# Layer 1 of a two-layer gated transformer: 14 of the 16 bias products on GpSimd instead of nine

## The chip, the cores and the metric

The kernel runs on the eight cores of one Trainium2 chip. Each core does one of the eight sequences of the batch by itself, and no data passes between cores. The metric is the device time of the slowest core in microseconds (us). Engines are called by the names of the profile: PE is TensorE, DVE is VectorE, ACT is ScalarE, POOL is GpSimd, SP is SyncE.

## The reference, cut to what matters

For each sequence (256 tokens of 128 features, 16 heads of 8 features each):

```
x = x + tanh(g) * causal_attention(layernorm(x), ctx, ctx)           # layer 0
x = x + tanh(g) * fp8_linear(layernorm(x))
q, k, v = layernorm(x) @ wq, ctx @ wk, ctx @ wv                       # layer 1
scores  = q k^T + bias[h, t, s]                # bias depends on s - t and the head only
attn    = softmax(scores) @ v
x = x + tanh(g) * (attn @ wo)
x = x + tanh(g) * mixture_of_8_experts(layernorm(x))                  # top 2, softmax gates
```

The change concerns the bias of layer 1 alone. The kernel never adds it to the scores. It computes exp(q k^T - max) and multiplies it by exp(bias), which it holds in SBUF as the table `ebias`. The bias product is therefore one elementwise product for each head, over 128 partitions and 2 x 256 columns of float32.

## The kernel before, in words

Everything of a core lies in SBUF, and each engine runs one instruction stream written by hand, with semaphores between them. For the attention of layer 1 the order of the work on all engines comes from one table, `order_of_layer1`. It gives each item a due time and sorts by it, and each engine walks that list and does its own items.

For each head `h` of layer 1 the items are:

- `first`: PE makes the scores with queries on the partitions, into a bank of `pS` or `pX` (L948), and DVE takes the negated row maxima from it (L697, `qx<-pS` or `qx<-pX`).
- `max` and `stack`, for a pair of heads: PE turns the maxima (L969), and ACT copies them to SBUF (`qB`, L352).
- `second`: PE makes the scores again with keys on the partitions, less the maxima (L979 and L981, `pE`), and ACT writes their exponentials to `probs` (L365).
- `bias`: the product of `probs` with `ebias`, in place, by POOL (L569) or by DVE (L826). `DVE_HEADS` says which heads DVE takes. Both engines wait for the semaphore `exp1` to reach `h + 1`. A POOL product raises `pmp1`, a DVE product `pmv1`.
- `values`, for a group of four heads, in two halves: PE multiplies `probs` with the values (L1010). Ahead of it PE waits until `pmp1` and `pmv1` have counted all products of the heads of that group and of the groups before it.
- `out`, `turn` and `heads`: the sums are copied out of PSUM (by ACT for the groups 0 and 1, by DVE at L702 for the groups 2 and 3), turned by PE (L1022) and divided by the sums of the exponentials (DVE, L711 and L714), once for the first two groups and once for the last two.

`probs` has room for three groups, so that the exponentials of group 3 wait for the values of group 0. PE takes its items strictly in the order of the list. There `values` of group 0 stands ahead of `first` of head 14, `values` of group 1 ahead of `second` of head 12, and `values` of groups 2 and 3 behind `second` of head 15.

Behind the attention come the projection by `wo`, the layernorm, the gates and the experts, as a chain of PE, DVE, ACT and POOL (L1150 to L1178 on PE). The table `ebias` was loaded long before.

Of the kernel before, what the change touches and what calls it, by code (L numbers as in the profile page):

```python
# [36 lines left out]
UNITS0 = 3 * NG  # L37
PIECES = 4
W = NT * S - P
DVE_HEADS = (2, 5, 8, 10, 12, 14, 15)  # L40


def on_diagonal(n):
# [51 lines left out]
def order_of_layer1():  # L95
# [42 lines left out]
    s0=UNITS0, max0=UNITS0, B0t=NP, B0v=NP, st0=H, exp0=H, pm0=H, av0=NG, ocv0=NG, oT0=NG,  # L138
    s1=H, max1=H, B1t=NP, B1a=NP, st1=H, exp1=H, pmp1=H - len(DVE_HEADS), pmv1=len(DVE_HEADS), av1=NG, oc1=2, ocv1=2, oT1=NG,
    v0c=1, k1p=1, k1c=1, v1p=1, v1c=1, rd0=4, at0=4, x1=2, x1b=2, b8g=1,  # L140
# [6 lines left out]
def gated_two_layer_kernel(nc, x, ctx_n, ctx_t, g_x, g_f, w8, w8s, b8, wq, wk, wv, wo, rel, wg, w1, w3,  # L147
# [7 lines left out]
    with ExitStack() as ctx:  # L155
# [336 lines left out]
        def _(pool):  # L492
# [71 lines left out]
            for item in ORDER1:  # L564
                if item[0] == "bias" and item[1] not in DVE_HEADS:
                    h = item[1]
# [27 lines left out]
        def _(dve):  # L594
# [109 lines left out]
            def heads_out(layer, last):  # L704

                hs = slice(HG * EARLY, H) if last else slice(0, HG * EARLY)
                n = hs.stop - hs.start
                dve.wait_ge(sems[f"oT{layer}"], NG if last else EARLY)
                ot = [pX[c][:, :].rearrange("p (h r) -> p h r", h=H)[:, hs, :] for c in range(NT)]
                for c in range(NT):  # L710
                    v.reciprocal(rd[layer][:, c, hs], ot[c][:, :, DH]).then_inc(sems[f"rd{layer}"], 1)  # L711
                for c in range(NT):
                    dve.wait_ge(sems[f"rd{layer}"], c + 1 + (NT if last else 0))
                    v.tensor_tensor(at[layer][:, c, :].rearrange("p (h e) -> p h e", h=H)[:, hs, :], ot[c][:, :, 0:DH],  # L714
                                    rd[layer][:, c, hs].unsqueeze(2).to_broadcast([P, n, DH]), ALU.mult).then_inc(sems[f"at{layer}"], 1)
# [94 lines left out]
            for item in ORDER1:  # L810
# [6 lines left out]
                elif item[0] == "heads":  # L817
                    heads_out(1, item[1])
                elif item[0] == "bias" and item[1] in DVE_HEADS:
                    h = item[1]  # L820
# [79 lines left out]
        def _(pe):  # L900
# [85 lines left out]
            def values(layer, g, kb):  # L986

                if kb == 0:
# [8 lines left out]
                    if layer:  # L997
                        in_group = [sum(h <= HG * g + HG - 1 and (h in DVE_HEADS) == dve for h in range(H)) for dve in (False, True)]
                        pe.wait_ge(sems["pmp1"], in_group[0])
# [228 lines left out]
```

## Time and profile before

| what | value |
|---|---|
| median of 2 runs | 77.5 us (77.49 to 77.51) |
| time of the profiled execution | 77.51 us |
| span of its slowest core (core 5), first to last instruction | 75.8 us |
| spans of the eight cores | 74.9 to 75.8 us |
| busy share of the span: PE, DVE, ACT, POOL | 82%, 83%, 62%, 48% |
| granted TensorE clock, mean of each core | 0.999 to 1.000 |
| attention of layer 1 on core 5 | from about 40 to 61.6 us of the span |

The time of an execution is a little longer than the span, here by 1.7 us, since it holds what lies ahead of the first instruction and behind the last. All times of the rows below are microseconds from the start of core 5's span. Busy shares are averages over stages that are bound by different engines, so the stage that a change touches has to be read by itself.

### The profile page before, as it was taken

Reading aid. Unit: us, or ns where it says so; the run is one execution under the profiler, and the core shown is the slowest. Engines: PE = TensorE matmul, PEld = TensorE weight load, DVE = VectorE, ACT = ScalarE, POOL = GpSimd, SP = SyncE. Lnnn points to the kernel's source line nnn. Section 1 sums busy time; section 2 is a strip of 40 time slices with the busy share of each in tenths; the row PEclk is TensorE's granted clock in tenths of the full one; section 3 lists DMA queues with packets and bytes.
Section 4 is the critical chain, followed back from the end, with each engine's and each line's share of the span. In section 5 each row is a group of like instructions: output and inputs, shape, how many; then the busy total and the mean of one; then the engine's idle time right before and its main releaser. Section 6 shows DMA issues by size and latency. Waiting matters only on the chain.

```text
span 75.8 us, 1548 instructions; the slowest of 8 cores (74.9 to 75.8 us)
## 1 busy us (share of the span) xinstructions
PE 62.5 (82%) x508; PEld 35.2 (47%) x508; DVE 63.0 (83%) x180; ACT 47.0 (62%) x106; POOL 36.7 (48%) x65
## 2 busy tenths in 40 slices
PE   2993979897889989998978798695975779999970
PEld 1332835665534656273845453442341358444450
DVE  5568789999999657997597999999999746799980
ACT  3416797499965999984438289649890011495900
POOL 6874183044656770610300069999994000639900
PEclk9999999999999999999999999999999999999999
DMA  0851597403979999600000000000000000000002
GB/s 0 186 131 15 119 243 189 117 1 42 213 128 248 201 227 401 219 6 0 0 0 0 0 9 4 0 0 0 0 0 0 0 0 9 0 0 0 4 0 69
DMA packets 6728, 5.27 MB, mean 70 GB/s; under 512 B 1040, under 2 KB 6672, under 8 KB 6720
## 3 DMA queue, kind: packets, MB, share of 16 engines
q1 hardware_dynamic: 6448, 5.04, 28.5%
q10 hardware_dynamic: 272, 0.13, 0.6%
q8 instruction: 4, 0.07, 0.4%
q14 instruction: 4, 0.03, 0.2%
HBM read 5.01 MB, written 0.16 MB: 68 GB/s over the span
## 4 chain that ended last, share of the span: by engine, by line
PE 41%; DVE 26%; ACT 19%; DMA 5%; issue 4%; POOL 1%; ACTq 0%; DVEq 0%
ACT kS L352 9%; DVE probs L826 9%; DVE qx L697 8%; PE pO L1010 6%; ACT probs L365 6%; DMA ctxn<-ctx_n 5%; PE pS L1170 4%; PE pE L979 3%; PE pO L1178 3%; PE pX L1170 2%; PE pE L1170 2%; PE pE L1109 1%; PE pE L917 1%; PE pS L948 1%; PE pX L1094 1%
## 5 line engine op out<-in xcount | busy, mean ns | idle before, releaser
L365 ACT ACTIVATE probs<-pE 128x384 f32<-128x384 f32 (+1 forms) x32 | 16.9, 549 | 5.7 <-PE pE L981 2.8
L569 POOL TENSOR_TENSOR probs<-probs,ebias 128x512 f32<-128x512 f32 x9 | 13.3, 1508 | 7.2 <-ACT probs L365 7.1
L697 DVE TENSOR_REDUCE qx<-pS 128x2 bf16<-128x512 f32 (+1 forms) x19 | 12.7, 689 | 0.7 <-PE pS L948 0.6
L550 POOL TENSOR_SCALAR_AFFINE_SELECT probs<-probs 128x256 f32<-128x256 f32 x16 | 6.8, 432 | 8.1 <-ACT probs L365 7.7
L979 PE MATMUL pE<-qB,kS 128*128 128x256 bf16 x32 | 8.5, 276 | 1.5 <-ACT probs L365 1.0
L1010 PE MATMUL pO<-probs,vals 128*9 128x256 f32 (+1 forms) x128 | 8.3, 354 | 1.5 <-DVE probs L826 1.2
L826 DVE TENSOR_TENSOR probs<-probs,ebias 128x512 f32<-128x512 f32 x7 | 8.7, 1265 | 0.0
L524 POOL TENSOR_TENSOR rs<-rs,minus_half 128x2 f32<-128x2 f32 x3 | 2.3, 751 | 8.6 <-DVE rs L615 8.6
L697 DVE TENSOR_REDUCE qx<-pX 128x2 bf16<-128x512 f32 x9 | 6.2, 688 | 0.0
L979 PEld LDWEIGHTS pE<-qB,kS 128*128 128x128 bf16 x32 | 3.1, 96 | 5.8 <-ACT probs L365 3.6
L1059 PE MATMUL pS<-blank 128*128 128x512 bf16 x12 | 4.4, 543 | 1.4 <-POOL blank L497 1.4
L969 PE MATMUL pX<-idb,qx 128*128 128x128 bf16 x32 | 4.4, 220 | 0.8 <-ACT qB L352 0.5
L948 PE MATMUL pS<-kS,qA 128*128 128x256 bf16 x22 | 4.1, 275 | 1.3 <-DVE qx L697 1.1
L352 ACT ACTIVATE kS<-pE 64x512 bf16<-64x512 bf16 x8 | 4.7, 590 | 0.6 <-PE pE L917 0.5
L1010 PEld LDWEIGHTS pO<-probs,vals 128*9 128x9 f32 x128 | 2.4, 89 | 4.7 <-issue 3.8
L981 PE MATMUL pE<-qB,kS 128*128 128x256 bf16 x16 | 4.4, 272 | 0.0
L469 ACT ACTIVATE th<-pS,rh 128x512 f32<-128x512 f32 x3 | 2.1, 687 | 3.4 <-POOL rh L524 2.4
L524 POOL TENSOR_TENSOR rh<-rh,minus_half 128x2 f32<-128x2 f32 x1 | 0.7, 689 | 7.1 <-DVE rh L618 7.1
L969 PEld LDWEIGHTS pX<-idb,qx 128*128 128x128 bf16 x32 | 2.5, 97 | 2.4 <-ACT qB L352 1.6
L352 ACT ACTIVATE qB<-pX 128x256 bf16<-128x256 bf16 x8 | 3.1, 385 | 0.9 <-PE pX L969 0.9
L1055 PE MATMUL pE<-blank 128*128 128x256 bf16 x26 | 3.5, 273 | 0.0
L702 DVE COPY o<-pO 128x256 f32<-128x256 f32 x6 | 2.5, 420 | 1.1 <-PE pO L1010 0.9
(223 smaller groups left out, 156.5 us busy)
## 6 DMA issues: line engine op xcount, KB each, us to landing
ebias<-bias_by_distance SPq DMA_DIRECT2D x4, 768.0 KB, 12.1
w_s<-w SPq DMA_DIRECT2D x2, 512.0 KB, 7.5
ctxn<-ctx_n ACTq DMA_DIRECT2D x1, 128.0 KB, 3.6
x_s<-x SPq DMA_DIRECT2D x1, 128.0 KB, 3.4
ctxt<-ctx_t SPq DMA_DIRECT2D x1, 128.0 KB, 3.6
out<-y SPq DMA_DIRECT2D x2, 64.0 KB, 1.6
wk_s<-wk SPq DMA_DIRECT2D x1, 64.0 KB, 3.8
wv_s<-wv SPq DMA_DIRECT2D x1, 64.0 KB, 3.5
```

What stands on the lines that cost most here:

```text
L352: nc.scalar.activation(dst, src, ACT.Copy).then_inc(sems[sem], 1)
L365: nc.scalar.activation(probs[layer][:, g % PB, j, :], pE[h % 2][:, 0:n], ACT.Exp, scale=1.0 if layer else SCALE).then_inc(sems[f"exp{layer ...
L550: pool.affine_select(out=pu, in_=pu, compare_op=ALU.is_ge, fill=0.0, base=0, pattern=[[0, NT], [1, P]], channel_multiplier=-1).then_inc(se ...
L569: pool.tensor_tensor(pu, pu, bias_of(h), ALU.mult).then_inc(sems["pmp1"], 1)
L697: v.tensor_reduce(dst, pS[n % 3][:, :].rearrange("p (n k) -> p n k", k=width), AX.X, ALU.max, negate=True).then_inc(sems[f"max{layer}"], 1)
L826: v.tensor_tensor(pu, pu, bias_of(h), ALU.mult).then_inc(sems["pmv1"], 1)
L948: last = mm(dst[:, c * S:(c + 1) * S], q[:, c * P:(c + 1) * P], k, start=True, stop=True)
L969: last = tr(dst[:, c * P:(c + 1) * P], qx[layer][:, n:n + 2, :, :].rearrange("p h s e -> p (h s e)"), idb[:, :])
L979: mm(dst[:, 0:S], k[:, 0:P], q, start=True, stop=True)
L981: last = mm(dst[:, S:2 * S], k[:, P:S], q, start=True, stop=True)
L1010: last = mm(dst, vals[layer][:, kb, HG * g + j, :], src, start=(kb == 0), stop=(kb == NT - 1), skip_group_check=True)
L1170: mm(bank[:, :], x3T[:, c * P:(c + 1) * P], w[:, cols], start=True, stop=True).then_inc(sems[sem], 1)
```

## The change

One line changes. In layer 1, DVE keeps the bias products of the heads 13 and 15, and POOL takes the other fourteen. The counts that the semaphores `pmp1` and `pmv1` are compared with are computed from `DVE_HEADS`, so they follow.

```diff
-DVE_HEADS = (2, 5, 8, 10, 12, 14, 15)
+DVE_HEADS = (13, 15)
```

Head 13 moves from POOL to DVE, and the heads 2, 5, 8, 10, 12 and 14 move from DVE to POOL.

On DVE this is the difference in the attention of layer 1, behind the maxima of the first nine heads (`qx` are the maxima, `probs` the exponentials):

```order
 L697 TENSOR_REDUCE qx<-pX 128x2
-L826 TENSOR_TENSOR probs<-probs,ebias 128x512
+L697 TENSOR_REDUCE qx<-pS 128x2 x2
+L697 TENSOR_REDUCE qx<-pX 128x2
 L697 TENSOR_REDUCE qx<-pS 128x2 x2
 L697 TENSOR_REDUCE qx<-pX 128x2
 L697 TENSOR_REDUCE qx<-pS 128x2
-L826 TENSOR_TENSOR probs<-probs,ebias 128x512
-L697 TENSOR_REDUCE qx<-pS 128x2
-L697 TENSOR_REDUCE qx<-pX 128x2
-L697 TENSOR_REDUCE qx<-pS 128x2
-L826 TENSOR_TENSOR probs<-probs,ebias 128x512 x5
+L826 TENSOR_TENSOR probs<-probs,ebias 128x512 x2
 L702 COPY o<-pO 128x256
```

All sixteen maxima now stand together. Before, two products stood among them and five behind; now two stand behind them.

On POOL this is the difference between the last root of the layernorm ahead of the attention (`rs`) and the one behind it (`rh`):

```order
 L524 TENSOR_TENSOR rs<-rs,minus_half 128x2
-L569 TENSOR_TENSOR probs<-probs,ebias 128x512 x9
+L569 TENSOR_TENSOR probs<-probs,ebias 128x512 x14
 L524 TENSOR_TENSOR rh<-rh,minus_half 128x2
```

Nothing else on POOL moves, and the five more products stand in front of the root `rh`.

PE's instructions keep their order. What changes is what the values (`pO`) wait for. These are the values of group 3 in both kernels' difference, behind the turns of the groups 0 and 1:

```order
 L1022 MATMUL pX<-idf,o 128x128
-L1010 MATMUL pO<-probs,vals 9x256 [waits pmv1,pmp1,oc1]
+L1010 MATMUL pO<-probs,vals 9x256 [waits pmp1,oc1]
 L1010 MATMUL pO<-probs,vals 9x256 x7
 L1010 MATMUL pO<-probs,vals 9x256 [waits pmv1,pmp1,oc1]
```

The first of these rows is group 2, which no longer waits for DVE at all. The last is group 3, which still waits for both engines, now for fourteen products of POOL and two of DVE.

## Rows read from the trace of the kernel before

**Rows 1.** The page: its heading and its part 1.
```profile
span 75.8 us, 1548 instructions; the slowest of 8 cores (74.9 to 75.8 us)
PE 62.5 (82%) x508; PEld 35.2 (47%) x508; DVE 63.0 (83%) x180; ACT 47.0 (62%) x106; POOL 36.7 (48%) x65
```

**Rows 2.** The chain of waits: start us, us, engine, output, line; layer 1's attention.
```profile
40.74 5.16 DVE qx L697 x9
...
53.29 5.62 DVE probs L826 x4
58.91 0.14 issue
59.04 1.09 PE pO L1010 x16
60.13 0.02 issue
60.15 0.44 DVE o L702
```

**Rows 3.** Timeline of POOL, one product each: start us, us, instruction [idle before <-releaser].
```profile
44.32 1.27 POOL L569 TENSOR_TENSOR probs<-probs,ebias 128x512 f32<-128x512 f32 x1 [7.07 <-ACT probs L365]
45.54 1.27 POOL L569 TENSOR_TENSOR probs<-probs,ebias 128x512 f32<-128x512 f32 x1
46.76 1.72 POOL L569 TENSOR_TENSOR probs<-probs,ebias 128x512 f32<-128x512 f32 x1
48.45 1.27 POOL L569 TENSOR_TENSOR probs<-probs,ebias 128x512 f32<-128x512 f32 x1
49.67 1.81 POOL L569 TENSOR_TENSOR probs<-probs,ebias 128x512 f32<-128x512 f32 x1
51.44 1.26 POOL L569 TENSOR_TENSOR probs<-probs,ebias 128x512 f32<-128x512 f32 x1
52.84 1.55 POOL L569 TENSOR_TENSOR probs<-probs,ebias 128x512 f32<-128x512 f32 x1
54.35 1.71 POOL L569 TENSOR_TENSOR probs<-probs,ebias 128x512 f32<-128x512 f32 x1
56.02 1.72 POOL L569 TENSOR_TENSOR probs<-probs,ebias 128x512 f32<-128x512 f32 x1
```

**Rows 4.** Timeline of DVE, one product each.
```profile
46.13 1.23 DVE L826 TENSOR_TENSOR probs<-probs,ebias 128x512 f32<-128x512 f32 x1
49.68 0.67 DVE L826 TENSOR_TENSOR probs<-probs,ebias 128x512 f32<-128x512 f32 x1
...
54.92 1.69 DVE L826 TENSOR_TENSOR probs<-probs,ebias 128x512 f32<-128x512 f32 x1
56.53 1.76 DVE L826 TENSOR_TENSOR probs<-probs,ebias 128x512 f32<-128x512 f32 x1
58.22 0.68 DVE L826 TENSOR_TENSOR probs<-probs,ebias 128x512 f32<-128x512 f32 x1
```

**Rows 5.** Timeline of ACT: exponentials of heads 0; 8; 9 and 10; 13, 14 and 15.
```profile
43.58 0.60 ACT L365 ACTIVATE probs<-pE 128x512 f32<-128x512 f32 x1 [0.56 <-PE pE L981]
...
51.13 0.60 ACT L365 ACTIVATE probs<-pE 128x512 f32<-128x512 f32 x1 [0.98 <-PE pE L981]
...
52.15 1.11 ACT L365 ACTIVATE probs<-pE 128x512 f32<-128x512 f32 x2
...
55.32 1.70 ACT L365 ACTIVATE probs<-pE 128x512 f32<-128x512 f32 x3
```

**Rows 6.** Layer 0: the last mask on POOL, and PE's values that waited for it.
```profile
26.41 0.41 POOL L550 TENSOR_SCALAR_AFFINE_SELECT probs<-probs 128x256 f32<-128x256 f32 x1 [0.20 <-ACT probs L365]
...
26.96 0.84 PE L1010 MATMUL pO<-probs,vals 128*9 128x256 f32 x16 [0.26 <-POOL probs L550]
```

**Rows 7.** Busy time by stretch: stretch, PE, PEld, DVE, ACT, POOL, granted clock, DMA share, GB/s.
```profile
58.00:62.00 4.00, 2.67 (x26) 1.54 (x26) 2.76 (x12) 0.00 (x0) 0.00 (x0) 1.00 0.00 0
```

**Rows 8.** Two lines' matmuls of 128x512 bf16: duration ns min/median/max, first and last start.
```profile
L1059 PE MATMUL pS<-blank x12: 379/620/634, 1.4 to 5.4; 128*128 128x512 bf16 x12
...
L950 PE MATMUL pS<-causal,idb x4: 376/376/379, 10.2 to 18.0; 128*128 128x512 bf16 x4
```

## The prediction

> **What bounds the kernel now.** I started from the busy shares [rows 1]: DVE 83%, PE 82%, POOL 48%. That invites moving work from DVE to POOL, but it averages over the whole kernel. The products live in one stage, so I read the chain of waits there [rows 2]. From 40.74 us the chain is DVE's maxima, and near the end of the stage it is DVE's products: four of them fill 53.29 to 58.91, then PE's last values start at 59.04, 0.14 us behind. So DVE does end the stage today. The question is when POOL would end it, and this needs POOL's own timeline, one product at a time.
>
> Nine products start on POOL from 44.32 on [rows 3]. They have two lengths. Those of about 1.27 us follow each other at 45.54 - 44.32 = 1.22 us. The others take 1.72 to 1.81 us. The DVE rows [rows 4] tell them apart, since the two engines plainly take turns:
> - DVE's product at 46.13 starts inside POOL's product that lasts to 46.81. It takes 1.23 us and ends at 47.36. POOL's next one, begun at 46.76, takes 1.72.
> - DVE's product at 49.68 takes 0.67 us, and POOL's, begun at the same time, 1.81.
> - From 54.35 both are slow on every product: POOL 1.71 and 1.72, DVE 1.69 and 1.76.
> - DVE's last product at 58.22, with POOL done, takes 0.68 again.
>
> POOL's products between 44.32 and 46.76 ran beside DVE's maxima, which read PSUM, and were not lengthened by them. So a POOL product costs 1.22 us of a path that both share, and a DVE product about 0.6, nearly in series. DVE's products near the end are slow because POOL is in their way, not because DVE lacks time.
>
> **What the change moves, step by step.**
>
> *Start of POOL.* Its first product waits for the exponentials of head 0, which end at 43.58 + 0.60 = 44.18 [rows 5]; it starts at 44.32. No DVE product lies ahead of that, so the start stays at 44.32.
>
> *POOL's own work.* Fourteen products instead of nine. Undisturbed they end at 44.32 + 13 x 1.22 + 1.27 = 61.45 us.
>
> *The two products left on DVE.* POOL will be in work all the time, so each of them falls into a POOL product. The measured prices are the longer distances from one start to the next: 48.45 - 46.76 = 1.69, that is 0.47 more, and 51.44 - 49.67 = 1.77, that is 0.55 more [rows 3]. I take 0.5 for each, 1.0 together. The bounds are nothing (DVE is served only in gaps; DVE's product at 46.13 did not lengthen the POOL product that it began in) and 1.1. A gain is excluded, as a second user of the path cannot free it. POOL's last product, head 14, then ends at 62.45.
>
> *Handing over to PE.* PE's wait for POOL has a row in layer 0: a mask ends at 26.82, and the values start at 26.96, 0.14 later [rows 6]. So the values of group 3 start at 62.59, where they started at 59.04 [rows 2]. This is 3.55 us later.
>
> *DVE's time.* It loses five products net. Its maxima of the last heads come 1.2 to 1.9 us earlier (the products of 46.13 and 49.68 stood ahead of them), which gives nothing at the end, as POOL has no use for earlier exponentials: it is in work without a gap. DVE's two products wait for the exponentials of heads 13 and 15. These end at 55.92 and 57.02 now [rows 5], and at most 1.4 us later then (next step); with a wait for POOL's current product the second one ends by about 60.3, ahead of POOL's 62.45. The copy of group 2's sums (L702) and the first quotients come earlier relative to the end of the stage, and they are off the chain already.
>
> *PE, held in the values.* PE takes its items in order. The values of group 0 now need POOL's products of heads 0 to 3, ending at 44.32 + 3 x 1.22 + 1.27 = 49.25. The values of group 1 need heads 4 to 7, ending at 44.32 + 7 x 1.22 + 1.27 = 54.13. The latter stands ahead of the second scores of heads 12 to 15. Today head 7 is POOL's sixth product and ends at 51.44 + 1.26 = 52.70 [rows 3], so PE is released at most 1.4 us later, and the exponentials of heads 12 to 15 with it. POOL needs head 8 at 54.1, whose exponentials are done at 51.73 today, and head 12 at 44.32 + 12 x 1.22 + 1.0 = 59.96. Head 12 is done ahead of head 13's start at 55.32 [rows 5], so by 56.7 with the delay. So POOL doesn't run dry; the cover is 2.4 us for head 8 and 3.2 us for head 12.
>
> *Behind the stage.* The chain from PE's last values on (copy at 60.15 [rows 2], turn, quotient, projection, experts) has the same instructions on the same engines, and POOL is idle when the root `rh` is due. All of it moves by the 3.55 us. No DMA moves.
>
> **Sum.** +3.55 us on the profiled execution's 77.51, which is also the top of the runs shown (median 77.5): **81.1 us**, 4.6% slower. Without any disturbance by DVE's two products it would be 80.1, with 0.55 for each 81.2.
>
> [...]
>
> **The rivals.**
>
> *TensorE's clock falls.* POOL now keeps PE waiting. PE's last second scores stand ahead of head 15's exponentials, which begin near 57.8 with the delay, and two short turns follow at once. Then only two groups of values are left, each 1.1 us [rows 2]: those of group 2 at about 60.1 (head 11 is POOL's twelfth product, 44.32 + 11 x 1.22 + 1.27 + 1.0 = 60.0), those of group 3 at 62.6. From 58.5 to 62.6 PE would be busy about 1.1 us. The emptiest stretch like it today has 2.67 of 4 us and kept the full clock, granted 1.00 [rows 7]. [...] Against it: the two empty pieces are only some 1.6 and 1.4 us long, with 1.1 us of values between them. One core is enough, since the slowest counts.
> [...]
>
> *POOL's products are shorter when DVE is still: not slower.* The place is POOL from about 52 us on, where DVE has nothing to do but two products. All POOL rows that I have lie beside a working DVE, so its maxima may cost POOL something that I count as its own. The stage ends within 2% (1.55 us) of today only if the values start by 60.59, POOL ends by 60.45, and a product takes (60.45 - 1.0 - 44.32) / 14 = 1.08 us or less; at 0.97 the time would be **77.5 us**, below that faster. Against it: the four undisturbed rows have 1.26 or 1.27 us whatever DVE did beside them. As the gain would begin at 52 us only, the remaining eight products would have to fall to 0.98 for the 2%.
>
> *POOL runs dry.* PE, held in the values, delivers exponentials too late. POOL did wait once: its product of 52.84 [rows 3] began 0.14 us behind the one before it, when head 9's exponentials were ready [rows 5]. If my covers of 2.4 and 3.2 us were wrong, one or two waits of about 1 us would give **82 to 83 us**.
>
> That the change is without effect is excluded by the order of instructions: POOL has fourteen products.
>
> **How the numbers follow.** POOL as the bound with its measured pitch: 0.77, at 80.1 to 81.7. The clock falls: 0.12, at 82 to 86. POOL runs dry: 0.06. POOL's products get shorter: 0.05, at 77.5 to 80. The predicted time is the first case's. The range of 80.0 to 82.9 takes in its bounds, most of the dry case and the cheaper part of the clock case; about 0.15 is left out. Two per cent, 1.55 us, is about what a measurement of this kernel can tell from no change: within 2% means 76.0 to 79.05. Most of the last rival lies above 79.05 too, so I give 0.01 to faster, 0.04 to within 2% and 0.95 to slower.
>
> **What would show each step.** In the changed profile POOL should start at 44.3 (core 5's clock), run fourteen products without a gap, twelve of 1.27 and two of 1.7 to 1.8, and end at 62.4. The chain of waits should hold POOL's `probs` L569 for some 18 us, followed by PE's values at 62.6. DVE should be idle for several us behind its maxima. The granted clock should be 1.00 from 58 to 66. I am wrong if POOL's pitch is not 1.22, if it shows idle time between products, or if the clock falls.

## The result, and the profile after

The changed kernel takes 1.063 times as long as the one before (95% interval 1.059 to 1.066), about 82.4 us against 77.51: clearly slower, and inside the forecast range. The sum had 81.1. The eleven executions lie between 82.03 and 84.03 us, with a median of 83.02, just above that range, where the kernel before stays within 0.06 us. The ratio leaves out executions that were slow on one half of the chip or slow as a whole, and as the falls of the clock described below can do the same, it stands for the milder executions.

The profiled execution took 83.01 us, its slowest core (3) has a span of 81.3. From the page, its heading, its part 1 and the rows of its part 2 for PE, POOL and the clock:

```profile
span 81.3 us, 1547 instructions; the slowest of 8 cores (79.1 to 81.3 us)
...
PE 67.0 (82%) x508; PEld 37.7 (46%) x508; DVE 58.5 (72%) x175; ACT 47.1 (58%) x106; POOL 41.5 (51%) x70
...
PE   3997899978989899989678977749852999999880
...
POOL 6854480135576707003002999999997000348910
PEclk9999999999999999999999999995697555999999
```

DVE has become the less busy engine, POOL is full through the stage, and the granted clock, 9 everywhere before, now has two dips. The chain of waits of core 3 (start us, us, engine, output, line) answers to [rows 2]:

```profile
43.55 0.61 ACT probs L365
...
44.29 18.10 POOL probs L569 x14
62.39 0.09 issue
62.48 1.90 PE pO L1010 x16
64.37 1.23 PE pX L1022 x4
...
67.12 1.20 PE pS L1154 x4
```

POOL's fourteen products are now the chain for 18.1 us. They end at 62.39 (forecast 62.45), and the values start at 62.48 (forecast 62.59), 3.44 us later than in [rows 2]. So far this is the forecast. Both of DVE's products lengthen POOL's last two, behind head 11's product, for which the values of group 2 wait (timelines of POOL and PE, core 3):

```profile
58.99 1.72 POOL L569 TENSOR_TENSOR probs<-probs,ebias 128x512 f32<-128x512 f32 x1
60.67 1.71 POOL L569 TENSOR_TENSOR probs<-probs,ebias 128x512 f32<-128x512 f32 x1
...
59.18 1.05 PE L1010 MATMUL pO<-probs,vals 128*9 128x256 f32 x16 [0.30 <-POOL probs L569]
62.48 1.90 PE L1010 MATMUL pO<-probs,vals 128*9 128x256 f32 x16 [2.25 <-POOL probs L569]
```

So group 2's values begin at 59.18 and not at the 60.1 of the forecast, and ahead of the last values PE then stands empty for 2.25 us in one piece, where 1.4 us was forecast.

The last values take 1.90 us where [rows 2] has 1.09, and what follows is stretched in the same way. The busy time by stretch of core 3 says why (columns as in [rows 7], the granted clock is third from the end):

```profile
52.00:56.00 4.00, 2.62 (x26) 0.84 (x26) 0.25 (x1) 2.70 (x7) 4.00 (x4) 0.89 0.00 0
56.00:60.00 4.00, 3.44 (x30) 1.76 (x26) 2.32 (x2) 2.47 (x6) 4.00 (x4) 0.69 0.00 0
60.00:62.00 2.00, 0.23 (x6) 0.00 (x0) 2.00 (x6) 0.00 (x0) 2.00 (x2) 0.98 0.00 0
62.00:68.00 6.00, 5.28 (x30) 3.25 (x31) 1.41 (x7) 0.35 (x2) 0.38 (x1) 0.50 0.01 3
```

From 62 to 68 us the granted clock is 0.50, behind a stretch in which PE worked 0.23 of 2 us. An earlier fall between 55 and 59 us (0.89 and 0.69 in the first two rows) lies beside POOL's products. Core 6 of the same execution is the comparison. It had the early fall, but the clock was full again when the last values came:

```profile
56.00:60.00 4.00, 3.46 (x34) 1.40 (x26) 1.81 (x2) 2.93 (x6) 4.00 (x4) 0.75 0.00 0
60.00:64.00 4.00, 1.72 (x26) 0.58 (x18) 2.50 (x7) 0.00 (x0) 2.45 (x2) 1.00 0.02 4
64.00:68.00 4.00, 3.42 (x22) 2.69 (x23) 2.33 (x13) 0.56 (x2) 0.00 (x0) 1.00 0.00 0
```

An empty stretch alone does not decide it. On core 2, PE did nothing at all from 60 to 62 us, and the clock stayed at 1.00 there and up to 72 us:

```profile
60.00:62.00 2.00, 0.00 (x0) 0.00 (x0) 2.00 (x2) 0.00 (x0) 1.07 (x1) 1.00 0.00 0
```

The same three points of PE's timeline on each core give the loss as it builds up (before: core 5):

| start of | before | after, core 6 | after, core 3 |
|---|---|---|---|
| last values, L1010 | 59.04 | 62.55 (+3.51) | 62.48 (+3.44) |
| projection, L1154 | 62.42 | 65.93 (+3.51) | 67.12 (+4.70) |
| first expert product, L1170 | 63.97 | 67.48 (+3.51) | 69.24 (+5.27) |

Where the clock holds, everything behind the stage is late by one constant, 3.51 us. Where it falls, another 1.8 us is added within 7 us. The clock fell at one place or both on all eight cores, with means of 0.937 to 0.979. The cores 2, 6 and 7, which had the early fall only, have spans of 79.1 to 79.3 us. The other five have 79.6 to 81.3, and the slowest sets the time.

### The profile page after: what moved, and what is told of

It reads as the page before. It is cut to its first block, busy times and chain, and to the rows that moved or that the text cites. A ratio compares the mean times of both kernels' runs of the same rounds, so it can differ in the third digit from the quotient of the medians.

```text
span 81.3 us, 1547 instructions; the slowest of 8 cores (79.1 to 81.3 us)
## 1 busy us (share of the span) xinstructions
PE 67.0 (82%) x508; PEld 37.7 (46%) x508; DVE 58.5 (72%) x175; ACT 47.1 (58%) x106; POOL 41.5 (51%) x70
## 2 busy tenths in 40 slices
DMA packets 6728, 5.27 MB, mean 65 GB/s; under 512 B 1040, under 2 KB 6672, under 8 KB 6720
## 4 chain that ended last, share of the span: by engine, by line
PE 31%; POOL 24%; ACT 16%; DVE 15%; issue 6%; DMA 4%; DVEq 0%; POOLq 0%; ACTq 0%
POOL probs L569 22%; ACT kS L352 8%; PE pO L1010 5%; DMA ctxn<-ctx_n 4%; ACT probs L365 4%; PE pE L979 3%; PE pO L1178 3%; DVE qx L697 2%; DVE ev L863 2%; DVE sil L857 2%; PE pX L1022 2%; PE pS L1154 1%; DVE bn L609 1%; PE pE L1109 1%; PE pE L917 1%
## 5 line engine op out<-in xcount | busy, mean ns | idle before, releaser
L569 POOL TENSOR_TENSOR probs<-probs,ebias 128x512 f32<-128x512 f32 x14 | 18.1, 1331 | 7.1 <-ACT probs L365 7.1
L1010 PE MATMUL pO<-probs,vals 128*9 128x256 f32 (+1 forms) x128 | 9.6, 399 | 4.5 <-POOL probs L569 4.2
L979 PE MATMUL pE<-qB,kS 128*128 128x256 bf16 x32 | 8.9, 288 | 1.2 <-ACT probs L365 1.0
L826 DVE TENSOR_TENSOR probs<-probs,ebias 128x512 f32<-128x512 f32 x2 | 3.6, 1826 | 5.4 <-ACT probs L365 5.4
L1059 PE MATMUL pS<-blank 128*128 128x512 bf16 x12 | 5.3, 632 | 1.4 <-POOL blank L497 1.4
L1010 PEld LDWEIGHTS pO<-probs,vals 128*9 128x9 f32 x128 | 2.6, 93 | 8.2 <-issue 7.5
L981 PE MATMUL pE<-qB,kS 128*128 128x256 bf16 x16 | 4.9, 306 | 0.0
```

What stands on the lines that cost most here:

```text
L569: pool.tensor_tensor(pu, pu, bias_of(h), ALU.mult).then_inc(sems["pmp1"], 1)
L826: v.tensor_tensor(pu, pu, bias_of(h), ALU.mult).then_inc(sems["pmv1"], 1)
L979: mm(dst[:, 0:S], k[:, 0:P], q, start=True, stop=True)
L981: last = mm(dst[:, S:2 * S], k[:, P:S], q, start=True, stop=True)
L1010: last = mm(dst, vals[layer][:, kb, HG * g + j, :], src, start=(kb == 0), stop=(kb == NT - 1), skip_group_check=True)
L1059: mm(pS[i % 2][:, :], blank[:, 0:P], blank[:, :], start=True, stop=True)
```

## The experiments

Theory A: POOL's products set the end of the stage, at 1.22 us each and about 0.5 us for each of DVE's, and what lies above that is the clock behind them. The rivals are that the excess has another cause, or that the clock readings are without effect.

### The clock held by blank matmuls

PE gets matmuls on a blank tile into a bank that nobody reads any more, in the places where it would wait: eight ahead of the values of group 1, eight ahead of group 2's, and sixteen ahead of group 3's, where the changed kernel's wait on core 3 was 2.25 us.

```diff
             def values(layer, g, kb):
 
+                if layer and kb == 0 and {1: 8, 2: 8, 3: 16}.get(g):
+                    pe.wait_ge(sems["max1"], H)
+                    keep_warm(pS[1], {1: 8, 2: 8, 3: 16}[g])
                 if kb == 0:
                     take(("O", g % 2), *out_copied(layer, g))
```

> [...] Theory A (POOL's fourteen products set the end of the stage, +3.5 us, and the rest of the loss is TensorE's lower clock behind them): granted clock 1.00 on all cores, PE's last values still start at about 62.5 us, time about 81.0 us (80.7 to 81.3), that is 1.3 to 1.5 us below the changed kernel. Theory B (the rest is something else, such as DVE's products held up by POOL or the tail's waits): clock 1.00 and still about 82.4 us. Theory C (the extra matmuls cannot hold the clock): clock below 0.98 on some cores and about 82.4 us.

Measured: 81.01 us (80.99 to 81.03), ratio 1.045 (1.044 to 1.047), a granted clock of 0.999 to 1.000 on all cores. PE's timeline of core 5 has the wait filled:

```profile
57.81 1.04 PE L1058 MATMUL pS<-blank 128*128 128x256 bf16 x8
59.66 1.05 PE L1013 MATMUL pO<-probs,vals 128*9 128x256 f32 x16 [0.82 <-POOL probs L569]
60.65 1.92 PE L1058 MATMUL pS<-blank 128*128 128x256 bf16 x16
62.52 0.83 PE L1013 MATMUL pO<-probs,vals 128*9 128x256 f32 x12
```

The sixteen ahead of the last values take 1.92 us, about 0.11 us from start to start. The last values start at 62.5 as in the changed kernel, and then run at full pace: all sixteen matmuls take 1.05 us, of which the window above shows twelve, where core 3 of the changed kernel took 1.90. POOL's fourteen products take 18.11 us, as before. Work that computes nothing has made the kernel 1.4 us faster (82.4 to 81.0; by the medians of all executions 83.02 to 81.01). The spread of the executions is gone as well. The part of Theory A that concerns the clock is shown, and both rivals to it have fallen. The prices of the products are tested further down.

Only the eight ahead of group 1 (`{1: 8}`):

> The changed kernel with only the 8 blank matmuls ahead of the values of group 1. The fall near 55 us should go away, that of 59 to 62 us should stay. Theory A says that the first fall lies in time in which POOL is the bound and costs nothing, so the time is that of the changed kernel, about 82.4 us, with a granted clock of 0.95 to 0.98 on the cores. If the first fall matters (it delays the exponentials or the values), the time is nearer to 81.5 us.

Measured: 82.98 us (82.41 to 83.35), ratio 1.070 (1.065 to 1.075). The clock means are 0.957 to 0.979, and no core has a fall ahead of 59 us any more. There is no gain: the median of all executions of the changed kernel is 83.02. In the profiled execution the late fall is now on all eight cores, where the changed kernel had it on five. Why the three that had only the early one are now hit as well is not shown.

Only the ones ahead of the groups 2 and 3 (`{2: 8, 3: 16}`):

> The changed kernel with only the 8 blank matmuls ahead of group 2's values and the 16 ahead of group 3's. The fall near 55 us stays on most cores, the one of 59 to 62 us goes. Theory A: about 81.1 us, as with all three, since only the second fall lies on the path. Rival (the first fall matters as well): 81.7 us or more.

Measured: 81.00 us (80.99 to 81.24), ratio 1.046 (1.044 to 1.048). Three cores (2, 5, 7) still have the early fall, with means of 0.976 to 0.978; two of them have spans of 78.5 and 78.7 us, and the third has 79.3, as have two cores without any fall. So the early fall is hidden behind POOL, and the late one makes the whole 1.4 us.

### All products on POOL

```diff
-DVE_HEADS = (13, 15)
+DVE_HEADS = ()
```

> All sixteen products on POOL, none on DVE. Price theory (1.22 us from start to start for a POOL product whatever DVE does beside it, and about 0.5 us of POOL's time for each DVE product): POOL ends at 44.3 + 15 x 1.22 + 1.27 = 63.9 us on a core that starts at 44.3, with all sixteen at 1.26 to 1.28 us, 1.4 us later than with fourteen and two, so 83.8 us where the changed kernel has 82.4. Rival (POOL's products are shorter once DVE stands still behind its maxima): products under 1.2 us from about 52 us on, and no more than 83 us. Rival (a DVE product holds POOL for as long as a POOL product of its own): the same 82.4 us.

Measured: 85.48 us (85.31 to 86.75), ratio 1.111 (1.102 to 1.120). The stage came as forecast, the time did not. The chain of waits of core 5 and its busy time by stretch:

```profile
44.31 19.66 POOL probs L569 x16
63.97 0.14 issue
64.10 1.90 PE pO L1010 x16
```
```profile
60.00:64.00 4.00, 0.26 (x8) 0.00 (x0) 0.93 (x5) 0.00 (x0) 3.96 (x4) 0.79 0.00 0
64.00:68.00 4.00, 3.90 (x25) 2.25 (x26) 1.02 (x5) 0.00 (x0) 0.00 (x0) 0.50 0.01 4
68.00:72.00 4.00, 3.75 (x16) 3.16 (x15) 2.00 (x10) 0.56 (x2) 0.00 (x0) 0.50 0.00 0
```

POOL ends at 63.97 (forecast 63.9) with all its products between 1.264 and 1.286 us, also while DVE stands still. That settles the rival of shorter products, and the one in which a DVE product costs as much as a POOL product: POOL ends 1.58 us later than with fourteen (62.39), and as two products more are 2.44 us, each of DVE's two had cost it 0.43 us. The surplus of 1.7 us over 83.8 is a longer clock fall, from 62.3 to 72.6 us on this core. With blank matmuls (`{1: 8, 2: 8, 3: 20}`):

> All sixteen products on POOL, with blank matmuls for TensorE while it waits: 8 ahead of the values of group 1, 8 ahead of group 2, 20 ahead of group 3. Theory A (1.22 us for each POOL product sets the stage, the clock made the rest): with the clock held, POOL ends at 63.97 us as without the blank matmuls, the last values start 0.14 later at 64.1 instead of 59.04 us in the kernel before, and the time is 77.5 + 5.1 = 82.6 us, 2.9 us below the 85.5 us of the same kernel without them. Rival (a clock fall is worth no more than the 1.4 us that it was with fourteen products): about 84.1 us.

Measured: 83.6 us (83.31 to 83.66), ratio 1.078 (1.075 to 1.080). This missed by 1 us, and the cores say how: seven have a clock of 1.000 and spans of 80.6 to 80.9 us, which with the 1.7 us around a span is the forecast 82.6. The twenty blank matmuls take 2.36 us of the wait, and 1.56 us of it stay empty. Core 2 fell after all and has 81.6 us. Its row for 60 to 64 us has PE busy 2.44 us at full clock, and the next one has a clock of 0.68:

```profile
60.00:64.00 4.00, 2.44 (x27) 1.96 (x28) 0.93 (x5) 0.00 (x0) 3.72 (x4) 1.00 0.00 0
64.00:68.00 4.00, 3.58 (x27) 2.36 (x20) 1.31 (x6) 0.28 (x1) 0.00 (x0) 0.68 0.00 0
```

Seven other cores with nearly the same PE timeline did not fall. One core of eight is enough, and each of the other three executions had one or two such cores as well.

### The price of DVE's two products

The heads 13 and 15 of the changed kernel stay in PSUM between the exponential and the product, so that DVE's product reads one SBUF tile and one PSUM tile. Blank matmuls are there to hold the clock (8, 8 and 10, as POOL is expected to end earlier than with 8, 8 and 16). PE's second scores of head 15 now also wait for DVE's product of head 13, which still holds their bank.

```diff
-                nc.scalar.activation(probs[layer][:, g % PB, j, :], pE[h % 2][:, 0:n], ACT.Exp,
+                dst = pE[h % 2][:, 0:n] if layer and h in DVE_HEADS else probs[layer][:, g % PB, j, :]
+                nc.scalar.activation(dst, pE[h % 2][:, 0:n], ACT.Exp,
...
-                    v.tensor_tensor(pu, pu, bias_of(h), ALU.mult).then_inc(sems["pmv1"], 1)
+                    v.tensor_tensor(pu, pE[h % 2][:, :].rearrange("p (c t) -> p c t", c=NT), bias_of(h), ALU.mult).then_inc(sems["pmv1"], 1)
...
-                take(("E", h % 2), f"exp{layer}", h + 1)
+                if layer and h in DVE_HEADS:
+                    take(("E", h % 2), "pmv1", DVE_HEADS.index(h) + 1)
+                else:
+                    take(("E", h % 2), f"exp{layer}", h + 1)
```

> The changed kernel with the blank matmuls (8, 8 and 10), and for the heads 13 and 15 ScalarE leaves the exponentials in their PSUM bank, from which DVE's product reads them (one SBUF input and one PSUM input instead of two SBUF inputs). Theory A (each of DVE's two products costs POOL 0.5 us when it reads two SBUF tiles, and nothing when one comes from PSUM): all fourteen POOL products at 1.26 to 1.28 us, POOL ends at 61.45 instead of 62.45 us on a core that starts at 44.3, the two DVE products take 0.7 us, time 80.0 us. Rival (it is DVE that pays for the sharing and the end does not depend on it): 81.0 us as with the blank matmuls alone.

Measured: 80.27 us (80.26 to 80.30), ratio 1.035 (1.034 to 1.036), 0.74 us below the 81.01, with a granted clock of 1.000 on all cores. The timeline of POOL, and the line of DVE's products (duration ns min/median/max), on core 3:

```profile
44.32 17.23 POOL L570 TENSOR_TENSOR probs<-probs,ebias 128x512 f32<-128x512 f32 x14 [7.06 <-ACT probs L366]
```
```profile
L827 DVE TENSOR_TENSOR probs<-pE,ebias x2: 692/692/692, 57.2 to 59.0; 128x512 f32<-128x512 f32 x2
```

POOL ends at 61.55 instead of 62.4, the longest of its products takes 1.297 us, and DVE's take 0.69 instead of up to 1.90. The last values began at 61.85 by the chain of waits, some 0.16 us later than POOL allowed, because the ten blank matmuls ahead of them end there: that is more than half of what is missing to 80.0. That chain runs over DVE's product of head 13 and PE and no longer over POOL, so the time of this run understates what POOL gained, and POOL's own end is the better measure.

### The sharing by itself

A program of its own, run once, with nothing of the reference in it: POOL multiplies two SBUF tiles of 128 x 512 float32, six times, while DVE does one of these, or nothing.

```
ins = v.tensor_tensor(vo[:, j, :], va[:, :], vb[:, :], ALU.mult)          # two SBUF inputs
ins = v.tensor_reduce(vm[:, j, :], ps[:, :] ..., AX.X, ALU.max)           # from PSUM
ins = v.tensor_scalar(vo[:, j, :], va[:, :], 2.0, None, ALU.mult)         # one SBUF input
ins = v.tensor_tensor(vo[:, j, :], vb[:, :], ps[:, :], ALU.mult)          # one SBUF, one PSUM input
```

> No part of the reference is computed here, only tiles of 128 x 512 float32 in six stages, to measure the sharing by itself: 6 POOL products alone; 12 DVE products alone; 6 and 12 together; 6 POOL products beside 11 maxima of DVE from PSUM; 6 beside 16 DVE products of a tile with a constant (one SBUF input); 6 beside 11 DVE products of an SBUF tile with a PSUM tile. Theory A (DVE products of two SBUF tiles and POOL products take turns): POOL alone 1.22 us from start to start, DVE alone 0.6; together 6 x 1.22 + 12 x 0.6 = 14.5 us less some overlap, DVE products up to 1.8 us long; beside maxima from PSUM 1.22 again. Rival (POOL's 1.22 us holds a part that DVE's maxima cost it): POOL alone clearly under 1.22 us. [...]

Busy time of the six stages (stretch, PE, PEld, DVE, POOL, granted clock, DMA share, GB/s):

```profile
3.00:10.60 7.60, 0.00 (x0) 0.00 (x0) 0.00 (x0) 7.36 (x6) 1.00 0.00 0
10.60:18.05 7.45, 0.00 (x0) 0.00 (x0) 7.32 (x13) 0.00 (x0) 1.00 0.00 0
18.05:31.80 13.75, 0.00 (x0) 0.00 (x0) 13.70 (x12) 10.08 (x6) 1.00 0.00 0
31.80:39.30 7.50, 0.00 (x0) 0.00 (x0) 6.68 (x12) 7.36 (x6) 1.00 0.00 0
39.30:51.20 11.90, 0.00 (x0) 0.00 (x0) 11.84 (x16) 8.50 (x6) 1.00 0.00 1
51.20:58.80 7.60, 0.00 (x0) 0.00 (x0) 6.67 (x11) 7.41 (x6) 1.00 0.00 0
```

POOL alone needs 7.36 us for its six, DVE alone 7.32 for its twelve, and together 13.70: 93% of the two in series. POOL's six take 10.08 us of that, with six of DVE's beside them, which is 0.45 us more for each of these; DVE's other six follow when POOL is done. Beside maxima from PSUM, and beside products with one PSUM input, POOL needs 7.36 and 7.41, and DVE's eleven 6.67 us, which is 0.6 each: no sharing. Beside products with a constant it is shared again (8.50 us for POOL). Alone with POOL done, these take 0.41 us, and beside it up to 1.49.

### Fewer products on POOL

If the products are nearly in series, a product is cheaper on DVE (0.6 us) than on POOL (1.22), and the change should be made the other way. These are `DVE_HEADS` lists in the kernel before.

```diff
-DVE_HEADS = (2, 5, 8, 10, 12, 14, 15)
+DVE_HEADS = (2, 5, 8, 10, 12, 13, 14, 15)
```

> The kernel before with head 13 moved from POOL to DVE: eight products each. Theory A (a POOL product takes 1.22 us of a path that both engines share, a DVE product 0.6, nearly in series): POOL ends at 56.1, DVE's products of heads 13, 14 and 15 follow at 0.6 us each and end at 58.4 instead of 58.9 us, time 77.0 us. Rival (DVE is simply full, each product more costs it 0.6 us or more): 78.1 us.

Measured: 77.05 us (77.03 to 77.33), ratio 0.994 (0.992 to 0.996). DVE's last product ends at 58.44 us, as Theory A had it (58.4).

```diff
-DVE_HEADS = (2, 5, 8, 10, 12, 14, 15)
+DVE_HEADS = (2, 5, 8, 10, 11, 12, 13, 14, 15)
```

> The kernel before with heads 11 and 13 moved from POOL to DVE: seven products on POOL, nine on DVE. Theory A: POOL ends at 54.4, DVE's products run at 0.6 us each behind it, the last waits for the exponentials of head 15 (57.0 us) and ends at about 57.9 instead of 58.9 us, time 76.5 us. Rival (DVE is full, each product more costs it 0.6 us): 78.7 us.

Measured: 76.56 us (76.55 to 76.89), ratio 0.987 (0.985 to 0.989). The chain of waits of core 1:

```profile
53.29 4.67 DVE probs L826 x6
57.96 0.14 issue
58.09 1.09 PE pO L1010 x16
```

Six products in 4.67 us, where [rows 2] has four in 5.62: once POOL has finished, DVE's products take 0.68 us again. DVE does two products more and is ready 0.95 us earlier.

```diff
-DVE_HEADS = (2, 5, 8, 10, 12, 14, 15)
+DVE_HEADS = (2, 5, 8, 9, 10, 11, 12, 13, 14, 15)
```

> The kernel before with heads 9, 11 and 13 moved from POOL to DVE: six products on POOL, ten on DVE. Theory A: the last POOL product ends at 52.7 us, DVE's product of head 9 no longer waits for POOL (1.1 us) and takes 0.6; the last product then waits for head 15's exponentials (57.02 us) and ends at 57.7 instead of 57.96 us with nine, time 76.3 us. Rival (DVE is full at nine): 77.2 us.

Measured: 76.50 us (76.49 to 76.69), ratio 0.987 (0.986 to 0.988), no different from nine. On the slowest core of the profiled execution (4), DVE's product of head 5 lost its turn to POOL and took 1.82 us instead of the 0.67 of [rows 4]:

```profile
49.67 1.82 DVE L826 TENSOR_TENSOR probs<-probs,ebias 128x512 f32<-128x512 f32 x1
```

But the cores 5, 6 and 7, where this did not happen, gained nothing either: their last values start at 58.01 us, those with nine at 58.09. DVE's products have caught up with ACT there and wait for its exponentials (core 5):

```profile
55.97 1.90 DVE L826 TENSOR_TENSOR probs<-probs,ebias 128x512 f32<-128x512 f32 x3 [0.30 <-ACT probs L365]
```

Head 15's exponentials end at 57.02 us in both kernels, and with ten products on DVE its last one starts at 57.18, with nine at 57.27. So with ten it is these exponentials that set the end, and with nine DVE was within 0.1 us of them.

```diff
-DVE_HEADS = (2, 5, 8, 10, 12, 14, 15)
+DVE_HEADS = (5, 8, 10, 11, 12, 13, 14, 15)
```

> As with nine products on DVE, but head 2 goes back to POOL, so that no DVE product stands among the first maxima (eight each). Theory A: DVE's maxima come 1.2 us earlier, but the values of group 1 wait for POOL's head 7 until 53.5 instead of 53.15 us, the exponentials of head 15 end at 57.4 and DVE's last product at 58.0: time 76.6 us, no better than nine. Rival (the earlier maxima count): 76.0 us or less.

Measured: 77.28 us (77.26 to 77.30), ratio 0.996 (0.995 to 0.998). Neither theory's number: the earlier maxima bring nothing (the other kernel with eight each has 77.05), but going back to eight costs 0.7 us against nine, not nothing. POOL now works until 55.1 us, and stands in the way of DVE's products (chain of core 6):

```profile
49.29 0.14 issue
49.43 0.62 PE pO L1010 x8
...
52.31 6.35 DVE probs L826 x7
```

DVE's last seven products begin 0.15 us later than with nine and take 6.43 us in the timeline instead of 5.88. I had counted PE's wait for POOL's products, 0.4 us, and not the sharing behind it.

## Why the prediction was right or wrong, point by point

- **DVE ends the stage before, and POOL is the place to look.** Right. The busy shares point the wrong way: DVE fell from 83% to 72% of the span, and the kernel became slower.
- **Start of POOL and its own work.** Right: 44.29 us on core 3, no gap, undisturbed products of 1.27 us, 1.22 from start to start.
- **DVE's two products cost POOL 0.5 us each.** Right in size on core 3: POOL's products of 58.99 and 60.67 take 1.72 and 1.71 us. With the sharing taken away POOL ended 0.85 us earlier, that is 0.43 for each. But it is not so on every core. On core 2 all POOL products take 1.26 to 1.28 us, and DVE paid instead: its product of head 13 took 4.05 us, while POOL's products went past it, and the last values there waited for DVE's second product and not for POOL (core 2's line of DVE's products, duration ns min/median/max):

```profile
L826 DVE TENSOR_TENSOR probs<-probs,ebias x2: 678/2363/4048, 57.6 to 61.5; 128x512 f32<-128x512 f32 x2
```

- **Handing over, and the sum up to the values.** Right: 62.48 against 62.59, +3.44 against +3.55.
- **Second product of DVE done by 60.3.** Too early: 61.25 us on core 3 and 62.2 on core 2, where it is later than POOL's last (61.07). The cause is the same.
- **PE held in the values; POOL does not run dry.** Right. The values of group 1 start at 54.28 on core 3, worked out as 54.13 + 0.14. POOL has no gap, so the rival in which it runs dry has fallen.
- **Behind the stage everything moves by the same amount.** This is the step that failed. It holds on core 6 (three times +3.51) and not on core 3 (+3.44, +4.70, +5.27). The sum of 81.1 is what the kernel takes with the clock held: 81.01.
- **The clock falls, chance 0.12, at 82 to 86 us.** The case was named, and its weight was wrong. No run ahead of the prediction shows what such a fall costs, and the 82 to 86 us were my estimate. What the runs showed in its place: at the slowest core the fall costs 1.8 us up to the experts; on the times it is 1.4 us (82.4 against 81.0), or 2.0 by the medians of all executions (83.02 against 81.01). The argument against it was two empty pieces of 1.6 and 1.4 us with 1.1 us of values between them. It had the second piece too short: both delays by DVE were put ahead of head 11's product, and on core 3 they came behind it, so the pieces were 0.30 and 2.25 us. Nor was a shorter piece safe: on core 4 the first one was 1.67 us long, and the values behind it already ran at a granted clock of 0.50 (1.90 us). In all, five of the eight cores fell there, and all eight in the kernel without the early fall. I had also watched only the place behind 58 us, and not the one around 50 to 54 us, where PE is held in the values of group 1: with eight blank matmuls there, no core has the first fall. With blank matmuls in all three places the granted clock stays at 0.999 to 1.000, at 81.01 us.
- **The range.** That 82.4 us lies between 80.0 and 82.9 is owed to the cheaper part of the clock case, which the range took in, and not to the sum, which is 1.3 us short of it. A granted clock below 1.00 between 58 and 66 us was named as a sign of being wrong, and it is there.
- **POOL's products get shorter when DVE is still.** Fallen: 1.264 to 1.286 us in the kernel with all sixteen, and 7.36 us for six both alone and beside maxima.

## What to carry to other kernels

Before work is moved to an idle engine, read from the timeline whether the two take turns. Here DVE's products lasted 0.68 us alone and 1.69 to 1.76 beside POOL's, so POOL was costing DVE more than it took off it, and moving two products the other way made the kernel 1.3% faster than before. A third brought nothing, as the exponentials then set the end. A stage that ends later can have a second price if PE waits in it, here 1.4 us: look at how empty PE becomes, and count the lower clock on the chain behind. Where a wait of PE can't be avoided, blank matmuls in it are worth a try, but they must end before the awaited data is there (ten of them ended 0.16 us late here), and where they left 1.56 us of the wait empty, one or two cores of eight still fell.

## What the runs showed of the hardware

- A DVE product of two SBUF tiles and a POOL product are served nearly in turn: 13.70 us together, 7.36 and 7.32 alone. The turns are not fair: a DVE product, 0.68 us alone, took 4.05 us beside POOL's on one core, and on another it was POOL that waited (1.72 and 1.71 us instead of 1.27).
- A DVE product with one input in PSUM doesn't take part (7.41 us for POOL's six, against 7.36 alone), but a product of one SBUF tile with a constant does (8.50). Why the product with a constant does is not shown; alone it took 0.41 us, where the product of two tiles took 0.68.
- The granted clock of one kernel in one execution falls at different points on different cores (early, late, or both), though their timelines are nearly the same. It was 0.50 on a core where PE had worked 0.23 of 2 us, and it stayed at 1.00 on one where PE had worked none of them. What separates the cores is left open, as no run here tells it apart.
